# Local attention on eight cores: rotary swap by transfers, causal masks as factors, one exponential for both heads

**Trace summary.** The page is one execution under the profiler, slowest core; times in us unless marked ns, Lnnn a source line. Parts: engine busy times, 40 slices in busy tenths (PEclk is TensorE's granted clock), DMA queues, the critical chain, the costliest instruction groups (busy, mean ns, idle before and its releaser), DMA issues.

```text
span 1993.6 us, 31488 instructions; the slowest of 8 cores (1980.9 to 1993.6 us)
## 1 busy us (share of the span) xinstructions
PE 1847.3 (93%) x10112; PEld 832.6 (42%) x10112; DVE 1141.7 (57%) x1713; ACT 942.3 (47%) x1694; POOL 430.0 (22%) x425
## 2 busy tenths in 40 slices
PE   3899999979998899999999898999899999999998
PEld 2244343433444344444444443444344444444443
DVE  6577676656667745666666636766773222232555
ACT  4756556458898532311333235999852121200222
POOL 3232323400003402444444520000530000010000
PEclk9799999988999999999999998999999999999999
DMA  8911111351001043343543261000103212260534
GB/s 216 165 46 62 40 54 48 74 116 22 1 2 33 12 105 70 75 90 66 111 90 81 51 110 25 12 1 1 33 12 54 43 32 43 32 102 8 162 137 159
DMA packets 108766, 129.28 MB, mean 65 GB/s; under 512 B 58848, under 2 KB 76896, under 8 KB 108608
## 3 DMA queue, kind: packets, MB, share of 16 engines
q0 software_dynamic: 31280, 70.53, 20.2%
q1 hardware_dynamic: 76512, 53.60, 9.1%
q10 hardware_dynamic: 816, 3.15, 0.5%
HBM read 155.62 MB, written 29.56 MB: 93 GB/s over the span
## 4 chain that ended last, share of the span: by engine, by line
PE 75%; ACT 7%; issue 6%; DVE 5%; POOL 3%; DMA 2%; SPq 1%; ACTq 0%; DVEq 0%; POOLq 0%
PE ps L2137 29%; PE ps L2331 6%; PE pw L1451 5%; PE ps L2395 4%; PE pw L2331 4%; PE pw L930 4%; PE ps L1494 3%; PE pw L2419 3%; PE pw L906 3%; PE pw L1513 3%; PE pw L1447 2%; PE ps L1499 2%; PE pw L1524 1%; ACT arena L741 1%; ACT arena L1646 1%
## 5 line engine op out<-in xcount | busy, mean ns | idle before, releaser
L2137 PE MATMUL ps<-arena 128*128 128x512 bf16 x2688 | 598.0, 380 | 3.3 <-DMA arena<-w1p 1.9
L2137 PEld LDWEIGHTS ps<-arena 128*128 128x128 bf16 x2688 | 256.6, 97 | 315.1 <-issue 9.2
L2152 ACT ACTIVATE arena<-ps,arena 128x512 bf16<-128x512 f32 x168 | 115.3, 688 | 429.0 <-PE ps L2137 428.9
L2168 DVE SCALAR_TENSOR_TENSOR arena<-ps,arena 128x512 bf16<-128x512 f32 x168 | 125.8, 749 | 313.1 <-ACT arena L2152 313.1
L1646 ACT ACTIVATE arena<-ps,arena 128x512 bf16<-128x512 f32 (+1 forms) x448 | 204.5, 528 | 7.9 <-PE ps L1499 6.1
L2331 PE MATMUL ps<-arena 128*128 128x512 bf16 x672 | 155.3, 385 | 3.2 <-DVE arena L2166 3.2
L2106 POOL DMA_DIRECT2D arena<-w1p x44 | 24.5, 557 | 547.7 <-PE ps L2137 309.5
L1451 PE MATMUL pw<-arena 128*128 128x512 bf16 x512 | 129.4, 398 | 5.9 <-ACT arena L1593 4.0
L930 PE MATMUL pw<-arena 128*128 128x512 bf16 x512 | 124.3, 396 | 10.2 <-DVE arena L650 8.4
L906 PE MATMUL pw<-arena 128*128 128x512 bf16 x512 | 117.5, 383 | 0.6 <-DVE arena L629 0.6
L1756 DVE TENSOR_TENSOR arena<-arena 32x512 bf16<-32x512 bf16 x256 | 106.6, 417 | 5.5 <-DVE arena L1766 0.5
(11 more groups left out here) (190 smaller groups left out, 2825.3 us busy)
## 6 DMA issues: line engine op xcount, KB each, us to landing
arena<-w1p POOLq DMA_DIRECT2D x42, 512.0 KB, 5.4
arena<-w2p POOLq DMA_DIRECT2D x32, 352.0 KB, 6.2
arena<-x POOLq DMA_DIRECT2D x16, 512.0 KB, 4.3
out<-arena SPq DMA_DIRECT2D x16, 512.0 KB, 2.6
arena<-wqkv POOLq DMA_DIRECT2D x16, 384.0 KB, 15.4
arena<-x SPq DMA_DIRECT2D x5, 1024.0 KB, 14.2
kk_d<-arena SPq DMA_DIRECT2D x32, 128.0 KB, 1.8
rq_d<-arena SPq DMA_DIRECT2D x32, 128.0 KB, 1.8
```

The source lines that it names most:

```text
L2137: i = e.e.matmul(m.pb[2 * (n % 2) + a], y.w1[p % 4][:, k * 256 + a * 128:k * 256 + a * 128 + 128], m.xn_at(k, t * 512, 512), start=(k == 0 ...
L2152: e.e.activation(y.ggb[n % 2], m.pb[2 * (n % 2) + 1], AF.Gelu, bias=y.b1v[:, 2 * p + 1:2 * p + 2]).then_inc(s("g_gg"), 1)
L2168: e.e.scalar_tensor_tensor(y.h4[p][:, t * 512:(t + 1) * 512], m.pb[2 * (n % 2)], y.b1v[:, 2 * p:2 * p + 1], y.ggb[n % 2], ALU.add, ALU.mul ...
```

**Timings so far.**

| what | number |
|---|---|
| time, median of 3 runs | 1990.84 us (1986.84 to 1991.89) |
| the profiled execution's own time | 1995.11 us |
| its span, slowest core (7) | 1993.6 us (the others 1980.9 to 1988.0) |
| mean granted TensorE clock, that core | 0.973 |
| busy: PE / DVE / ACT / POOL | 93% / 57% / 47% / 22% |
| attention of the first layer | from about 418 us to 650 us |
| attention of the second layer | from about 1205 us to 1440 us |
| stretch 425 to 450 us: PE / DVE / ACT busy, clock | 19.56 / 20.90 / 19.48 of 25 us, 0.96 |
| stretch 475 to 500 us: PE / DVE / ACT busy, clock | 22.06 / 16.32 / 21.88 of 25 us, 0.86 |
| stretch 550 to 575 us: PE / DVE / ACT busy, clock | 24.39 / 16.46 / 22.65 of 25 us, 1.00 |
| stretch 625 to 650 us: PE / DVE / ACT busy, clock | 20.65 / 19.97 / 21.07 of 25 us, 0.93 |

**Task.**

```python
def reference(...):                       # x: (8, 2048, 1024)
    xn = _layernorm(x)
    s = _L0_attn_ref(xn, ...)             # recurrent layer
    g = _silu(_L0_ffn_ref(xn, ...))       # two layers of _layer below
    return x + s * g

DIM, DEPTH, HEADS, DIM_HEAD, WINDOW, QK_SCALE = 1024, 2, 8, 64, 512, 8.0

def _layer(x, wqkv, qs, ksc, wo, lg, lb, w1, b1, w2, b2):
    q, k, v = jnp.split(shift_token(x) @ wqkv, 3, axis=-1)   # then split in heads
    q = l2norm(q) * qs
    k = l2norm(k) * ksc
    q, k = rotary_xpos(q, k)      # q * cos * scale + rotate_half(q) * sin * scale; k with 1 / scale
    o = local_attention(q, k, v)  # sim = (8 q) k; mask = (i < j) | (i > j + WINDOW) | (j == -1);
                                  # softmax over this window's and the previous window's 512 keys
    x = x + o @ wo
    h = layernorm(shift_token(x)) @ w1 + b1
    a, g = jnp.split(h, 2, axis=-1)
    return x + (a * gelu(g)) @ w2 + b2
```

**Change tried.** The two halves of each head are swapped by four transfers of 32 KB each, started by SyncE, from the copied q (or k) into t1; VectorE then multiplies the swapped tile whole, with tables stored in the swapped order, adds the cosine product, and multiplies by the norm. The masks are tables of 1 and 0, and VectorE multiplies them into the exponentials, four instructions for each step (two in the first window); the mask matmuls go. k gets its norm as q does: one matmul of 512 columns, logarithm and exponential of 128x512, and a product at the end; the exponentials then have the constant scale 8.0, and one instruction takes both heads of a block, from two adjoining banks. The blocks of a step come in the order 3, 7, 2, 6, 1, 5, 0, 4. VectorE copies v out of PSUM, except that ScalarE still does so in the first window. In the first window VectorE squares k, and the first step's scores start inside the last fronts. The order of the work on each engine is changed with it, and the early pieces of the layer norm (LN_EARLY) are cut into smaller parts. In the first layer norm two semaphores become one.

```diff
-        self.ps = [es.enter_context(nc.psum_tensor(f"ps{i}", [128, 512], F32)).ap() for i in range(4)]
+        self.pq = [es.enter_context(nc.psum_tensor(f"pq{i}", [128, 1024], F32)).ap() for i in range(2)]
+        self.ps = [q[:, 512 * i:512 * i + 512] for q in self.pq for i in range(2)]
...
+        y.rnk = y.at[1][1][:, 0:1024].bitcast(F32)
...
-    return (3, 4, 2, 5, 1, 6, 0, 7) if w else (4, 5, 6, 7)
+    return (3, 7, 2, 6, 1, 5, 0, 4) if w else (4, 5, 6, 7)
...
+def mask_no(g):
+    l, i = divmod(g, 16)
+    return 56 * l + (2 * i if i < 4 else 8 + 4 * (i - 4))
...
-    return m.pb[3 if what == "k" and w == 0 else R_BANK]
+    return m.pb[O_BANK if what == "k" and w == 0 else R_BANK]
...
-    if what == "q":
-        i = t.matmul(m.pb[R_BANK], m.blk, m.lay[l].sq[0], start=True, stop=True)
-    else:
-        for kt in range(4):
-            i = t.matmul(square_bank(m, what, w)[:, 2 * kt:2 * kt + 2], m.lay[l].sq[1][:, kt * 128:(kt + 1) * 128], m.blockones,
-                         start=True, stop=True)
-    i.then_inc(s("a_ss"), 1)
+    t.matmul(square_bank(m, what, w), m.blk, m.lay[l].sq["qk".index(what)], start=True, stop=True).then_inc(s("a_ss"), 1)
...
+    e.wait_ge(s("a_exp"), score_no(g) // 2 + j - 1)
     for hh in range(2):
         r0 = 64 * hh
-        e.wait_ge(s("a_exp"), score_no(g) + 2 * j + hh - 3)
         t.matmul(m.pb[S_BANK + 2 * (j % 2) + hh][:, 0:n],
                  kf[r0:r0 + 64, ic * 512 + (kt % 4) * 128:ic * 512 + (kt % 4 + 1) * 128],
-                 m.lay[l].aq[r0:r0 + 64, ic * 512 + tq0:ic * 512 + tq0 + n], start=True, stop=False)
-    for hh in range(2):
-        c = 0 if kt >= 4 else n - 128
-        t.matmul(m.pb[S_BANK + 2 * (j % 2) + hh][:, c:c + 128], m.identb,
-                 m.masks[:, 128 * (kt // 4):128 * (kt // 4) + 128], start=False, stop=True).then_inc(s("a_sm"), 1)
+                 m.lay[l].aq[r0:r0 + 64, ic * 512 + tq0:ic * 512 + tq0 + n], start=True, stop=True).then_inc(s("a_sm"), 1)
 def pe_values(e, m, s, l, w, ic, hh):
     t = e.e
     g = 16 * l + 4 * w + ic
-    e.wait_ge(s("a_exp"), score_no(g + 1) - 1 + hh)
+    e.wait_ge(s("a_msk"), mask_no(g + 1))
...
+        if ic >= 3:
+            pe_scores(e, m, s, l, 0, 0, 2 * ic - 6)
         if ic < 4:
             pe_front(e, m, s, l, "v", 0, ic)
-    for j in range(4):
-        pe_scores(e, m, s, l, 0, 0, j)
+        if ic >= 3:
+            pe_scores(e, m, s, l, 0, 0, 2 * ic - 5)
     for i in range(16):
         w, ic = divmod(i, 4)
         wn, icn = divmod(i + 1, 4)
...
                 if left:
                     pe_scores(e, m, s, l, *left.pop(0))
-        scores(2)
+        scores(1)
         if front:
             pe_front(e, m, s, l, "q", w + 1, ic)
         scores(1)
...
         scores(1)
         if not wo:
             pe_front(e, m, s, l, "v", w + 1, ic)
-            scores(1)
         pe_values(e, m, s, l, w, ic, 1)
         scores(1)
         if wo and front:
...
         scores(1)
         if front:
             pe_square_sums(e, m, s, l, "k", w + 1, ic)
-        if wo:
+        if wo and front:
+            pe_out(e, m, s, l, w - 1, 2 * ic + 1)
+        scores(1)
+        if wo and not front:
             pe_out(e, m, s, l, w - 1, 2 * ic + 1)
         scores(1)
         if i in (12, 13):
...
-    e.wait_ge(s("a_t1"), 2 * (g - 1) + (1 if what == "q" else 2))
-    e.wait_ge(s("a_t2"), 2 * (g - 1) + (1 if what == "q" else 2))
+    e.wait_ge(s("a_rot"), max(0, rot_no(g - 1, what, "sin")))
...
+def copy_v(e, m, s, l, w, ts_, copy):
     fw = 4 * l + w
     bank = m.pb[F_BANK + F_NO["v", w, ts_] % 2]
     e.wait_ge(s("a_vm"), 4 * fw + ts_ + 1)
+    e.wait_ge(s("a_v"), 4 * fw + ts_)
     wait_ones(e, s, l, w)
     if w > 1:
         e.wait_ge(s("a_avm"), 2 * 4 * (fw - 1))
-    e.e.activation(m.lay[l].vt[w % 3].rearrange("p (t c k e) -> p t c k e", t=4, c=4, k=3)[:, ts_, :, 0:3:2, :],
-                   bank.rearrange("p (c k e) -> p c k e", c=4, k=2), AF.Copy).then_inc(s("a_v"), 1)
+    copy(m.lay[l].vt[w % 3].rearrange("p (t c k e) -> p t c k e", t=4, c=4, k=3)[:, ts_, :, 0:3:2, :],
+         bank.rearrange("p (c k e) -> p c k e", c=4, k=2)).then_inc(s("a_v"), 1)
+def act_copy_v(e, m, s, l, w, ts_):
+    copy_v(e, m, s, l, w, ts_, lambda out, x: e.e.activation(out, x, AF.Copy))
+def dve_copy_v(e, m, s, l, w, ts_):
+    copy_v(e, m, s, l, w, ts_, e.e.tensor_copy)
...
+def k_norm(m, l, w):
+    return m.lay[l].rn if w else m.lay[l].rnk
 def act_norm_k(e, m, s, l, w, ic):
     sc = e.e
     g = 16 * l + 4 * w + ic
     e.wait_ge(s("a_ss"), 2 * g + 2)
-    e.wait_ge(s("a_rks"), g)
-    sc.activation(m.lay[l].rkt, square_bank(m, "k", w)[:, 0:8], AF.Ln, bias=m.cc[1e-30]).then_inc(s("a_rk"), 1)
+    e.wait_ge(s("a_kf"), g)
+    if w:
+        e.wait_ge(s("a_qf"), g + 1)
+    rk = k_norm(m, l, w)
+    sc.activation(rk, square_bank(m, "k", w), AF.Ln, bias=m.cc[1e-30]).then_inc(s("a_rk"), 1)
     e.wait_ge(s("a_rk"), 2 * g + 1)
-    sc.activation(m.lay[l].rkt, m.lay[l].rkt, AF.Exp, scale=-0.5).then_inc(s("a_rk"), 1)
+    sc.activation(rk, rk, AF.Exp, scale=-0.5).then_inc(s("a_rk"), 1)
+def both_heads(m, l, g):
+    b = g % 2
+    y = m.lay[l]
+    return y.at_all[:, 5120 * b:5120 * (b + 1)].rearrange("p (h c) -> p h c", h=2)
 def act_scores(e, m, s, l, w, ic, j):
     g = 16 * l + 4 * w + ic
-    kt = order(w)[j]
-    tq0, n, o = block(kt)
-    wk = w if kt >= 4 else w - 1
-    e.wait_ge(s("a_rks"), g + 1)
-    for hh in range(2):
-        e.wait_ge(s("a_sm"), score_no(g) + 2 * j + hh + 1)
-        e.wait_ge(s("a_avm"), 2 * (g - 2) + hh + 1)
-        c = ((wk % 2) * 4 + ic) * 8 + 2 * (kt % 4) + hh
-        e.e.activation(m.lay[l].at[g % 2][hh][:, o:o + n], m.pb[S_BANK + 2 * (j % 2) + hh][:, 0:n], AF.Exp,
-                       scale=m.lay[l].rk8[:, c:c + 1]).then_inc(s("a_exp"), 1)
+    tq0, n, o = block(order(w)[j])
+    e.wait_ge(s("a_sm"), score_no(g) + 2 * j + 2)
+    e.wait_ge(s("a_avm"), 2 * (g - 2) + 2)
+    if g % 16 == 1:
+        e.wait_ge(s("a_kf"), 16 * l + 4)
+    e.e.activation(both_heads(m, l, g)[:, :, o:o + n], m.pq[j % 2].rearrange("p (h t) -> p h t", h=2)[:, :, 0:n], AF.Exp,
+                   scale=8.0).then_inc(s("a_exp"), 1)
...
             act_norm_q(e, m, s, l, w + 1, ic)
         scores(1)
-        if w == 0:
-            act_copy_v(e, m, s, l, w + 1, ic)
         act_den(e, m, s, l, w, ic, 1, 0)
         scores(1)
         act_den(e, m, s, l, w, ic, 1, 1)
-        if i in (13, 14):
-            act_ln_rs(e, m, s, l, i - 13)
         if i == 15:
             act_ln_squares(e, m, s, l, 2, 5, 8)
-        if w and front:
-            act_copy_v(e, m, s, l, w + 1, ic)
-        scores(1)
+        scores(2)
         if front:
             act_norm_k(e, m, s, l, w + 1, ic)
         scores(1)
+        if i in (13, 14):
+            act_ln_rs(e, m, s, l, i - 13)
...
+def rot_no(g, what, step):
+    return 6 * g + (3 if what == "k" else 0) + {"cos": 1, "sin": 2, "sum": 3}[step]
+def sync_swap(e, m, s, l, what, w, ic):
+    g = 16 * l + 4 * w + ic
+    j = 0 if what == "q" else 1
+    x = (m.lay[l].qb, m.lay[l].kb)[j]
...
+    e.wait_ge(s("a_" + what + "b"), g + 1)
+    e.wait_ge(s("a_" + what + "f"), g)
+    for r in range(0, 128, 32):
+        x0 = r + 32 if r % 64 == 0 else r - 32
+        e.e.dma_start(out=m.lay[l].t1[j][r:r + 32, :], in_=x[x0:x0 + 32, :]).then_inc(s("a_sw" + what), 16)
...
-    for r in range(0, 128, 32):
-        x0 = r + 32 if r % 64 == 0 else r - 32
-        i = e.e.tensor_tensor(m.lay[l].t2[r:r + 32, :], x[x0:x0 + 32, :],
-                              m.lay[l].rope[w % 2][x0:x0 + 32, 1024 * j + 512:1024 * j + 1024], ALU.mult)
-    i.then_inc(s("a_t2"), 1)
...
+def dve_square(e, m, s, l, what, w, ic):
...
+    if w == 0:
+        e.wait_ge(s("a_sq"), 2 * g + 1)
+    e.e.tensor_tensor(m.lay[l].sq[j], x, x, ALU.mult).then_inc(s("a_sq"), 1)
...
 def dve_cos(e, m, s, l, what, w, ic):
...
+    e.wait_ge(s("a_rot"), rot_no(g, what, "cos") - 1)
+    e.e.tensor_tensor(m.lay[l].t2, x, m.lay[l].rope[w % 2][:, 1024 * j:1024 * j + 512], ALU.mult).then_inc(s("a_rot"), 1)
...
+def dve_sin(e, m, s, l, what, w, ic):
     g = 16 * l + 4 * w + ic
+    j = 0 if what == "q" else 1
+    e.wait_ge(s("a_sw" + what), 64 * (g + 1))
+    x = m.lay[l].t1[j]
+    e.e.tensor_tensor(x, x, m.lay[l].rope[w % 2][:, 1024 * j + 512:1024 * j + 1024], ALU.mult).then_inc(s("a_rot"), 1)
+def dve_sum(e, m, s, l, what, w, ic):
+    g = 16 * l + 4 * w + ic
+    x = m.lay[l].t1[0 if what == "q" else 1]
+    e.wait_ge(s("a_rot"), rot_no(g, what, "sin"))
+    e.e.tensor_tensor(x, x, m.lay[l].t2, ALU.add).then_inc(s("a_rot"), 1)
 def dve_q_end(e, m, s, l, w, ic):
     g = 16 * l + 4 * w + ic
-    e.wait_ge(s("a_t3"), g + 1)
+    e.wait_ge(s("a_rot"), rot_no(g, "q", "sum"))
     e.wait_ge(s("a_rq"), 2 * g + 2)
     e.wait_ge(s("a_sm"), score_no(g - 3) if g >= 3 else 0)
     e.e.scalar_tensor_tensor(m.lay[l].aq[:, ic * 512:(ic + 1) * 512], m.lay[l].rn, 1e12, m.lay[l].t1[0], ALU.min, ALU.mult).then_inc(s("a_qf"), 1)
```

(153 more changed lines are left out.)

51 lines of the change are left out of this document (19 added, 32 removed).

**After the run.** Slower: a run takes 1.0% more time than it did.

The kernel after took 2011.28 us in the median; the runs of before beside it took 1990.18 us. The ratio is 1.0105, 95% interval 1.0085 to 1.0125: about 21 us slower. The forecast was 1963 us. One of the four executions behind 2011.28 us was slower (2034.32 us), with four cores at a lower clock than the others, and such executions are left out of every ratio and of the times of the experiments. The profiled execution's slowest core spanned 2008.5 us, at a mean clock of 0.971 (0.973 before), so over the whole span the clock does not tell the two apart.

A forecast was written before the change was run, and what follows sets the result against it. TensorE's own work was taken to set the pace, ScalarE close behind. Per layer, full steps give 11 us, shorter steps 2, starting fronts 1 to 2, the last four nothing: about 14, 28 in all, so 1963 us, range 1942 to 1984.

The forecast's parts named there:

- the transfers take some 2 us each and are issued well ahead: Swap transfers in the attention stages: some 2 us each, issued well ahead; no cost in time was counted for them.
- shrink by 6 to 8 us: Attention's beginning, each layer: four shorter steps give about 2 us together, fronts at the start 1 to 2.
- The full step: Middle of attention: a step falls by 1.4 us to 12.6; eight in each layer give 11 us.
- the 1.0 us forecast: TensorE in a full step: 16 mask matmuls go, 2.2 us a step, of which half, 1.0 us, was counted.
- the 11.2 that the sum gave: ScalarE in a full step: merged exponentials save 1.7 us, v's copy 0.6, k's norms add 0.8; 1.5 less of 12.7.
- off the path: VectorE in a full step: swaps go, masks, v and k's longer end come; 9.3 us become about 10, not setting the pace.
- The shorter steps: Four steps ahead of the full ones, 9.5 us each: a gain of about 2 us together in each layer.
- The last four steps: End of attention in each layer: bound by the layer norm's chain, so no gain.
- The way named for a slower end: VectorE waits for swaps and masks, banks come late, 24 front steps grow about 0.5 us each: 2003 us; slower by over 0.3%: 0.08.
- the 0.2 us forecast: ScalarE's exponentials: about 0.2 us of fixed cost in each, so eight merged pairs save 1.7 us a step.

**Why the prediction was wrong.**

**The outcome and its cause.** The kernel went from 1990.18 to 2011.28 us, where 1963 was forecast. The main cause is the swap of halves by four transfers, issued one behind the other by SyncE. With only that part put into the kernel before, it took 1.0121 times the time of before; the whole change took 1.0105 times. With one transfer in place of four, of the same bytes (the exchange itself left out), the changed kernel took 0.9955 times the time of before, 30 us less than with four. So the number of issues sets the price. The rest of the change, laid on top of the transfers, moved the time by less than the intervals of the two ratios. A smaller part, 0.4% of the time, comes from the copy of v on VectorE, which took back gain in the steps behind the first window.

**The step that failed: "the transfers take some 2 us each and are issued well ahead".** The flight was right: 1.9 us from issue to landing in the median. But one issue holds SyncE for 0.58 us, four for q and four for k follow each other, and the swap can't be issued ahead: it needs the copy of q or k out of PSUM, and also the tile that the last q or k still occupies. From the first issue to the last landing that is 3.7 us, three issues at 0.6 us and 1.9 us from the start of the fourth to its landing; with one transfer it is 2.0 us. VectorE works in order and stood for transfers for 67.2 us in the trace. At the start of attention, where there are no other steps to fill in, this became a loop of 8.8 us from the third copy of q to the fourth in place of 6.3. The starts (before the first step) and first windows (the four short steps behind) of both layers grew by 21.0 us, where the forecast had them shrink by 6 to 8 us. In the first layer the first pair of heads alone took 5.0 us more: there single issues took up to 2.69 us and single landings up to 10.7 us while loads of 1024 and 512 KB were in flight. That the loads are the reason is not shown. The Trainium skill, "DMA: Bandwidth & Descriptors", section "Anatomy of one DMA — SWDGE (gpsimd) path", gives a fixed cost of about 2 us for a transfer that GpSimd issues; the 1.9 us of this trace, for transfers that SyncE issues, agree. The same page of the Trainium skill, section "Issuing engines are not separate DMA queues", says of the time to initiate a transfer that it is "usually small relative to the DMA itself"; here 0.58 us beside 1.9 us is not small once four are in a row. The rule of that page of the Trainium skill for many small transfers, to coalesce them into a large one (section "Rules for kernel authors"), is borne out by the run with one.

**The full step: right in its work, wrong in its waits.** The forecast for a step behind the first window was 12.6 us from 14.0. The work did fall: with four steps in 54.63 us, TensorE was busy for 0.88 x 13.66 = 12.0 us of a step in place of 0.98 x 14.0 = 13.7, more than the 1.0 us forecast; ScalarE for 0.84 x 13.66 = 11.5 us, close to the 11.2 that the sum gave; VectorE for 9.7 us, as forecast. But seven of the eight such steps of a layer took 94.9 and 96.6 us, 13.6 and 13.8 us each (98.4 and 98.6 us before). The step that failed is the judgement that VectorE, at about 10 us of work, is "off the path". It isn't a matter of its sum: the copy of v frees the bank for the next q, and it stood behind some 7 us of ordered work on VectorE that begins when k has been copied. TensorE waited 5.8 us for it in 58 us of full steps. With v copied by ScalarE again that wait was gone, seven steps took 92.7 and 92.6 us, and the whole kernel 1.0063 times before. Without masks (92.4 and 91.7 us) and with one transfer for each swap (92.0 and 92.6 us) it fell to 1.5 and 1.7 us. So 13.1 to 13.2 us a step were reached along three ways that shorten the same wait, and less along none; the rest of the gap to 12.6 us wasn't taken apart.

**The shorter steps: a misreading that cost little.** The forecast took four steps of 9.5 us in the first window. Only three are so short in the kernel before; the fourth takes 15.4 us, and the four together 44.2 and 44.1 us. They grew by 3.8 and 3.9 us where about 2 us of gain were forecast, and with one transfer for each swap that growth was gone (42.9 and 42.6 us).

**The last four steps: "nothing".** The stretch of the last full step and these four took 1.7 us more in the first layer and 0.3 in the second; without masks they took 3.1 and 2.8 us less than that, so the masks on a VectorE that is already busy there have a small price, as against none in the forecast.

**The way named for a slower end.** The forecast's risk was VectorE standing in order for swaps and masks, 0.5 us in each of 24 steps with fronts, 2003 us. VectorE standing for swaps is what happened; the size and the place were not as named. It cost 21.0 us in the starts and first windows, 13.3 of them in the starts, which are no part of the 24 steps, while the full steps still gained 5.5 us. The masks had little part in it: without them starts and first windows kept their lengths within 0.6 us.

**Why the transfers could not simply be dropped.** With the swap back on VectorE in the changed kernel it took 2053 and 2055 us, some 60 us more than before. The starts returned to 34.9 and 35.3 us, but from the square of k to the copy of v VectorE then had 9.1 us of unbroken work in place of 7.2, and a full step took 115.3 / 7 = 16.5 us. The granted clock added to it: it fell to its lower level (1.2 of 2.4 GHz) after TensorE had stood some 2.6 us for the copy of v, and the front of q behind took 2.8 to 3.0 us on average in place of 1.89. So the effects don't add up one by one: the rest of the change is a loss of some 60 us without the transfers and nearly nothing with them. The transfers relieve VectorE of a chain that the rest of the change had lengthened.

**What stays open.** The growth of the stretches of attention adds up to 17.5 of some 21 us. The first layer's feed-forward stage took 4.0 us less than before (546.3 against 550.3, median of the cores), as it did with transfers alone (547.4); no run isolates why. The first copy of q came 2.6 us later, which it did not with the transfers alone. Both are small beside the differences between cores.

**What to carry to other kernels.**

A transfer has two prices: its flight, which other work can cover, and its issue, which holds the issuing engine and adds up over pieces; count pieces times issue before the flight, and look at what the transfer must wait for before calling it "ahead". An in-order engine with busy time to spare can still set the pace: trace the loop from each bank's release back through that engine's order, and sum what stands between. Put the instruction that releases a bank where that way is shortest, and judge a stage without overlap, such as the start, by its own chain.

**What the runs showed that was not expected.**

- The issue of a 32 KB transfer of 32 partitions took SyncE 0.51 to 0.59 us for 237 of the 256, and one of 128 KB over 128 partitions 0.465 us: four times the bytes over four times the partitions made an issue no dearer. While large loads were in flight at the start of the first layer single issues took up to 2.69 us and single landings up to 10.7 us.
- One exponential over 128x1024 took 1.00 us where two of 128x512 took 1.28 in the kernel before, and one over 128x256 took 0.38 where two of 128x128 took 0.63: 0.25 to 0.28 us for each merged pair, a little more than the 0.2 us forecast.
- Leaving the masks out (four products of 128x512 elements at 0.42 us in a full step) took 31 us off VectorE's busy time (1141.6 to 1110.3 us) and some 13 us off the kernel, though VectorE was busy for only 57% of it: in the full steps and the ends they stood in the way of what TensorE waited for.
